# Four gather-and-sum passes written out without loops, waits in groups of four, and a rearranged last stage

### Which function is being tuned?

```python
def _hconv(x, W, b, src, dst, n):
    xt = x @ W
    m = segment_sum(xt[src], dst, n) * Binv[:, None]
    out = segment_sum(m[dst], src, n) * Dinv[:, None]
    return out + b

xn = layernorm(x)
h = prelu(_hconv(xn, W1, b1, src, dst, n), a)
h = prelu(_hconv(h, W2, b2, src, dst, n) + xn, a)
x = x + h + linear_attention(xn)            # 8 heads of 64
xn2 = layernorm(layernorm(x)) * gamma + beta
logits = xn2 @ Wr + br                      # 8 experts, the best 2 of each row
x = x + weighted sum over the 2 experts of gelu(xn2 @ W1[e] + b1[e]) @ W2[e] + b2[e]
```

### What was edited?

- The loops of the passes, of the first sort's columns, of the scatter, of the first normalisation and (on TensorE) of the last stage are written out; semaphores are waited on with constants, and columns of index tiles are named by constants.
- GpSimd takes row numbers straight from the sorted list; ScalarE's copy of them is gone. Each gather waits for the one sum that frees its buffer.
- TensorE waits once for four gathers and once for four one-hots. In passes 2 and 3 the sums are 256 columns wide without the count (the counts of passes 0 and 1 are kept), eight fit in PSUM, and they are handed over in groups of 4; in passes 0 and 1 in groups of 2.
- The rings of the sort's one-hots go from 8 to 16 columns; the first normalisation's stores are waited for by part of the ring instead of by whole turns.
- Last stage: the division by the count comes after the second weights, one norm with both norms' scale folded in takes the place of two, ScalarE applies it, gamma and beta are folded into the experts' weights during pass 3, and loads are double-buffered.

```diff
 def gather_pass(p):
-    with pool.Fori(0, TURNS) as i:
-        for k in range(U):
-            if k % IB == 0:
-                pool.wait_ge(s_idxb[p], i * (U // IB) + (k // IB + 1))
-                pool.wait_ge(s_acc[p], i * U + (k + IB))
-                settle(pool)
-            gp.indirect_dma_start(gbuf[:, k, 0:F], None, tables[p],
-                                  bass.IndirectOffsetOnAxis(idxb[:, k:k + 1], 0)).then_inc(s_g[k], 16)
+    pool.wait_ge(s_idx[p % 2], 1)
+    for c in range(NC):
+        pool.wait_ge(s_acc[p], c + 1)
+        gp.indirect_dma_start(gbuf[:, c % U, 0:F], None, tables[p],
+                              bass.IndirectOffsetOnAxis(idx[p % 2][:, c:c + 1], 0)).then_inc(s_g[c % U // IB], 16)
...
 def add_chunk(p, i, k, block_of):
-    if k % GP == 0:
-        dve.wait_ge(s_mm[p], i * (U // GP) + (k // GP + 1))
+    if k % group(p) == 0:
+        dve.wait_ge(s_mm[p], i * (U // group(p)) + (k // group(p) + 1))
     dve.wait_ge(s_acc[p], i * U + (U + k))
-    a = accs[p % 2][:, ds(block_of[k], 1), :].rearrange("p a f -> p (a f)")
-    TT(a, a, PS[:, 4 + k % AB, 0:FC], ALU.add).then_inc(s_acc[p], 1)
+    a = accs[p % 2][:, ds(block_of[k], 1), 0:width(p)].rearrange("p a f -> p (a f)")
+    TT(a, a, chunk_sum(p, k), ALU.add).then_inc(s_acc[p], 1)
 def one_hot(p, i, k):
-    TS(ohg[:, k % U, :], iota_1[:, :], dl[p % 2][:, ds(i * U + k, 1)], None, ALU.is_equal).then_inc(s_ohg[p], 1)
+    m = TS(ohg[:, k % U, :], iota_1[:, :], dl[p % 2][:, i * U + k:i * U + k + 1], None, ALU.is_equal)
+    if k % IB == IB - 1:
+        m.then_inc(s_ohg[p], 1)
 def acc_pass(p, start, end, body=None):
...
-    with dve.Fori(start, end) as i:
+    for i in range(start, end):
         block_of = block_numbers(p, i)
         for k in range(U):
...
 def product_pass(p, start, end, body=None, columns=False):
-    with pe.Fori(start, end) as i:
+    for i in range(start, end):
         for k in range(U):
-            if p:
-                pe.wait_ge(s_ohg[p], i * U + (k + 1))
-            elif k % 8 == 0:
+            if p == 0 and k % 8 == 0:
                 pe.wait_ge(s_ohg[p], i * 2 + (k // 8 + 1))
-            pe.wait_ge(s_g[k], (i + (p * TURNS + 1)) * 16)
-            if k % GP == 0:
-                pe.wait_ge(s_acc[p], i * U + (U + k + GP - AB))
-            m = MM(PS[:, 4 + k % AB, 0:FC], ohg[:, k, :], gbuf[:, k, :], start=True, stop=True)
-            if k % GP == GP - 1:
+            if p and k % IB == 0:
+                pe.wait_ge(s_ohg[p], i * (U // IB) + (k // IB + 1))
+            if k % IB == 0:
+                pe.wait_ge(s_g[k // IB], (i + (p * TURNS + 1)) * (IB * 16))
+            if k % group(p) == 0:
+                pe.wait_ge(s_acc[p], i * U + (U + k + group(p) - banked(p)))
+            m = MM(chunk_sum(p, k), ohg[:, k, :], gbuf[:, k, 0:width(p)], start=True, stop=True)
+            if k % group(p) == group(p) - 1:
                 m.then_inc(s_mm[p], 1)
...
 # the last stage, on VectorE
-    link(norm(lambda j: accs[1][:, ds(q * G + j, 1), 0:F].rearrange("p a f -> p (a f)"), lambda j: low[:, j, :], s_v1, s_d1, q, n))
-    norm(lambda j: low[:, j, :], lambda j: low[:, j, :], s_v2, s_d2, q, n).then_inc(s_xh, 1)
+    TS(rstd[:, 0, 0:n], mv[:, 0:n, 1], 1.0 + EPS, EPS * EPS, ALU.mult, ALU.add).then_inc(s_v1, 1)
...
+    STT(out=rstd[:, 4, 0:n], in0=mv[:, 0:n, 0], scalar=-1.0, in1=rstd[:, 2, 0:n], op0=ALU.mult, op1=ALU.mult).then_inc(s_v1, 1)
 # and on GpSimd
-    link(gp.tensor_tensor(v, v, fr["gb"][:, 0, :].unsqueeze(1).broadcast_to([P, n, F]), ALU.mult))
-    gp.tensor_tensor(v, v, fr["gb"][:, 1, :].unsqueeze(1).broadcast_to([P, n, F]), ALU.add).then_inc(s_xf, 1)
```

More of the change, by code:

```diff
@@ L74, in gps_layer, with width, banked, group @@
     HALF = P // 2
+    NH = (NB + 1) // 2
     IB = 4
     FC = F + 1
-    AB = 4
-    GP = 2
-    RING = 8
+    RING = 16
+    def width(p):
+        return FC if p < 2 else F
+    def banked(p):
+        return 4 if p < 2 else 8
+    def group(p):
+        return 2 if p < 2 else 4
     SG = 4
-    LEAD = 6
+    LEAD = 8
     OH = 8
@@ L96, in gps_layer @@
     NG = NB // G
+    assert U // IB == ER and OH % IB == 0
     assert NB % R7 == 0 and NB == NG * G + 1 and NG % 2 == 0 and SORT_TURNS % 2 == 0 and HC <= 512
@@ L264, in gps_layer @@
         s_used = sem("s_used")
[L265 to L269, removed]
+        s_stat, s_sd, s_ln, s_xn, s_xtc, s_t1c, s_xpad = [
+            sem(n) for n in ("s_stat", "s_sd", "s_ln", "s_xn", "s_xtc", "s_t1c", "s_xpad")]
+        s_lnd = [sem(f"s_lnd{n}") for n in range(3)]
+        s_g = [sem(f"s_g{k}") for k in range(U // IB)]
+        s_ohg, s_mm, s_acc = [[sem(f"{n}_{p}") for p in range(4)] for n in ("s_ohg", "s_mm", "s_acc")]
         s_zero, s_fin, s_tab = sem("s_zero"), sem("s_fin"), sem("s_tab")
@@ L358, in _ @@
             sp.dma_start(wout_d, ln["woutT"]).then_inc(s_wd, 16)
[L359 to L373, removed]
+            for b in range(NB + 2):
+                if b < NB:
+                    sp.wait_ge(s_xn, b + 1)
+                    sp.dma_start(xn_d[b * P:(b + 1) * P, :], ln["xn"][:, b % R7, :]).then_inc(s_lnd[PART_OF[b % R7]], 16)
+                if b >= 2:
+                    sp.wait_ge(s_t1c, b - 1)
+                    sp.dma_start(tables[0][(b - 2) * P:(b - 1) * P, :], ln["t1"][:, (b - 2) % R7, :]).then_inc(s_lnd[PART_OF[(b - 2) % R7]], 16)
+                if b < NB:
+                    sp.wait_ge(s_xtc, b + 1)
+                    sp.dma_start(xt_d[b * P:(b + 1) * P, :], ln["xt"][:, b % R7, :]).then_inc(s_lnd[PART_OF[b % R7]], 16)
             chunk_blocks(1)
@@ L425, in load @@
             def load(q, par, n):
-                if not (isinstance(q, int) and q == 0):
-                    sp.wait_ge(s_v1, q)
+                if not (isinstance(q, int) and q < 2):
+                    sp.wait_ge(s_v1, q * 2 - 3)
                     settle(sp)
-                sp.dma_start(fo["skip"][:, 0:n, :], rows(skip_d, q * G, n)).then_inc(s_fl, 16)
-                sp.dma_start(fo["resid"][:, 0:n, :], rows(resid_d, q * G, n)).then_inc(s_fl, 16)
+                sp.dma_start(skips[par][:, 0:n, :], rows(skip_d, q * G, n)).then_inc(s_fl[par], 16)
+                sp.dma_start(resids[par][:, 0:n, :], rows(resid_d, q * G, n)).then_inc(s_fl[par], 16)
             def store(q, par, n):
@@ L440, in _ @@
             sp.wait_ge(s_fin, 3 * NR7 + 1)
-            load(0, 0, G)
-            by_group(sp, lambda q, par, n: None, lambda q, par, n: None if n < G else load(q + 1, 1 - par, G if (not isinstance(q, int) or q < NG - 1) else 1),
-                     store)
+            by_group(sp, load, lambda q, par, n: None, store)
             sp.sem_inc(s_yfreed, ER)
@@ new lines, in gather_pass, with scatter @@
+                for c in range(NC):
+                    pool.wait_ge(s_acc[p], c + 1)
+                    gp.indirect_dma_start(gbuf[:, c % U, 0:F], None, tables[p],
+                                          bass.IndirectOffsetOnAxis(idx[p % 2][:, c:c + 1], 0)).then_inc(s_g[c % U // IB], 16)
+            def scatter(i, h):
+                if i:
+                    pool.wait_ge(s_sc[h], i * (U * 16))
+                for c in range((2 * i + h) * U, (2 * i + h + 1) * U):
+                    gp.indirect_dma_start(scattered_d, bass.IndirectOffsetOnAxis(ln["place"][:, c:c + 1], 0),
+                                          ln["edge"][:, c:c + 1], None).then_inc(s_sc[h], 16)
@@ L537, in _ @@
+            pool.wait_ge(s_wkvc, 2)
+            gp.memset(gbuf[:, :, F:FC], 1.0).then_inc(s_zero, 1)
             pool.wait_ge(s_emptied, 16)
             pool.wait_ge(s_places, 1)
[L539 to L542, removed]
+            for i in range(SC_TURNS):
                 for h in range(2):
-                    pool.wait_ge(s_sc[h], i * (U * 16))
-                    scatter(h, i * 2 * U + h * U)
@@ L546, in _ @@
-            link.leave(SC_TURNS - 1)
+                    scatter(i, h)
             for h in range(2):
                 pool.wait_ge(s_sc[h], SC_TURNS * U * 16)
-            pool.wait_ge(s_lnfree, NR7 + 1)
+            for n in range(3):
+                pool.wait_ge(s_lnd[n], NR7 * PART[n] * 48)
             pool.wait_ge(s_wd, 32)
@@ L622, in _, with normalized @@
             act.wait_ge(s_ln, 1)
[L623 to L635, removed]
+            def normalized(b):
+                if b >= R7 and b % R7 in (0, 3, 5):
+                    n = PART_OF[b % R7]
+                    act.wait_ge(s_lnd[n], b // R7 * PART[n] * 48)
+                A(ln["xn"][:, b % R7, :], x_sb[:, b, :], ACT.Identity,
+                  bias=mean_c[:, b:b + 1], scale=rstd_c[:, b:b + 1]).then_inc(s_xn, 1)
+            normalized(0)
+            for b in range(NB + 2):
+                if b + 1 < NB:
+                    normalized(b + 1)
+                act.wait_ge(s_rank, NB + b + 1)
+                if b >= 2:
+                    A(ln["t1"][:, (b - 2) % R7, :], PS[:, 6 + b % 2, 0:F], ACT.Copy).then_inc(s_t1c, 1)
+                if b < NB:
```

(143 more changed lines are left out.)

196 lines of the change are left out of this document (87 added, 109 removed).

### What did one profiled run look like?

The page is one execution under the profiler, slowest core; times in us unless marked ns, Lnnn a source line. Parts: engine busy times, 40 slices in busy tenths (PEclk is TensorE's granted clock), DMA queues, the critical chain, the costliest instruction groups (busy, mean ns, idle before and its releaser), DMA issues.

```text
span 8527.5 us, 93336 instructions
## 1 busy us (share of the span) xinstructions
PE 4631.3 (54%) x16858; PEld 2887.9 (34%) x16859; DVE 3792.6 (44%) x11251; ACT 1384.7 (16%) x4213; POOL 4110.0 (48%) x4256
## 2 busy tenths in 40 slices
PE   3126976666666645545444454444444544454796
PEld 1014533333333323333332233332232333334564
DVE  5105754444444444444445444444433444467323
ACT  0004843333333300000000000000000000000242
POOL 3771034444444455555555466555566666632342
PEclk7558988888888867777776677777666666666898
DMA  2002012222222242222223333333442222231114
GB/s 85 1 21 71 0 42 59 60 61 58 58 59 60 58 111 76 79 76 76 78 76 74 104 111 110 103 108 104 103 143 86 85 84 86 83 74 51 34 62 130
DMA packets 330998, 639.22 MB, mean 75 GB/s; under 512 B 81809, under 2 KB 201445, under 8 KB 330449
## 3 DMA queue, kind: packets, MB, share of 16 engines
q0 software_dynamic: 191808, 490.67, 21.2%
q1 hardware_dynamic: 131396, 140.16, 5.0%
q10 hardware_dynamic: 7756, 7.97, 0.3%
HBM read 551.49 MB, written 87.01 MB: 75 GB/s over the span
## 4 chain that ended last, share of the span: by engine, by line
issue 17%; PE 14%; DVE 11%; DVEq 11%; another core or an unknown queue 1%; DMA 1%; ACT 0%; SPq 0%; POOL 0%; POOLq 0%; ACTq 0%
PE PS L1342 7%; DVE ohg L949 3%; DVE acc L940 3%; DVEq L940 2%; DVEq L938 2%; DVEq L949 2%; PE PS L1483 2%; PE PS L1506 2%; DVEq L931 1%; DVEq L937 1%; PE PS L1463 1%; PE PS L1499 1%; DMA gbuf<-ye_d 1%; PE PS L1407 0%
## 5 line engine op out<-in xcount | busy, mean ns | idle before, releaser
L525 POOL DMA_INDIRECT gbuf<-table,idxb x3520 | 3359.2, 954 | 3016.9 <-ACT idxb L650 1195.5
L1342 PE MATMUL PS<-gbuf,ohg 128*128 128x257 f32 x7040 | 2512.4, 489 | 2940.0 <-issue 1530.3
L1342 PEld LDWEIGHTS PS<-gbuf,ohg 128*128 128x128 f32 x7040 | 1558.8, 240 | 3812.8 <-issue 1904.5
L940 DVE TENSOR_TENSOR acc<-acc,PS 128x257 f32 x3520 | 1498.3, 426 | 3039.0 <-remote 1097.6
L949 DVE TENSOR_SCALAR ohg<-iota,dl 128x128 f32<-128x128 f16 x2664 | 803.9, 309 | 446.8 <-issue 422.4
L1311 PE MATMUL PS<-region 128*128 128x440 f16 x3328 | 826.5, 374 | 0.0
L650 ACT COPY idxb<-idx 128x4 int32 (+1 forms) x884 | 168.0, 190 | 3526.4 <-DVE acc L940 2614.4
L640 ACT ACTIVATE region<-region,acc 128x128 f16<-128x128 f16 x838 | 336.4, 401 | 1267.1 <-DVE region L891 1112.9
L1311 PEld LDWEIGHTS PS<-region 128*128 128x128 f16 x3328 | 348.5, 105 | 320.8 <-issue 76.6
L534 POOL DMA_INDIRECT scattered_d<-acc x384 | 369.8, 963 | 139.3 <-issue 124.9
L890 DVE TENSOR_SCALAR region<-iota_c,acc 128x880 f16<-128x880 f16 x838 | 393.7, 470 | 53.1 <-issue 53.1
(11 more groups left out here) (282 smaller groups left out, 3813.2 us busy)
## 6 DMA issues: line engine op xcount, KB each, us to landing
gbuf<-table,idxb POOLq DMA_INDIRECT x3520
table<-acc SPq DMA_DIRECT2D x21, 896.0 KB, 6.7
region<-xt_d SPq DMA_DIRECT2D x98, 128.0 KB
gbuf<-ye_d SPq DMA_DIRECT2D x12, 1024.0 KB, 7.5
xpad_d<-acc SPq DMA_DIRECT2D x1, 6272.0 KB, 20.7
xn_d<-acc SPq DMA_DIRECT2D x49, 128.0 KB
xt_d<-acc SPq DMA_DIRECT2D x49, 128.0 KB
table<-acc SPq DMA_DIRECT2D x49, 128.0 KB
```

The source lines that it names most:

```text
L525: gp.indirect_dma_start(gbuf[:, k, 0:F], None, tables[p], bass.IndirectOffsetOnAxis(idxb[:, k:k + 1], 0)).then_inc(s_g[k], 16)
L940: TT(a, a, PS[:, 4 + k % AB, 0:FC], ALU.add).then_inc(s_acc[p], 1)
L1342: m = MM(PS[:, 4 + k % AB, 0:FC], ohg[:, k, :], gbuf[:, k, :], start=True, stop=True)
```

### How long did it take before?

| | |
|---|---|
| median of 3 runs | 8,529.2 us |
| profiled execution: time, span | 8,529.2 us, 8,527.5 us |
| granted TensorE clock, mean | 0.745 |
| TensorE busy (matmul, weight load) | 54%, 34% |
| VectorE busy | 44% |
| ScalarE busy | 16% |
| GpSimd busy | 48% |
| DMA, mean over the span | 75 GB/s |

### What was predicted before the run?

The prediction took the four passes, paced by GpSimd's gathers, to bound the kernel: 8,529 - 1,500 (passes) - 85 (last stage) - 40 (front) = 6,904, said as 6,950 us, range 6,700 to 7,450.

### Faster or slower?

Change in run time: -13.5%.

The changed kernel takes 7,382.6 us (median of 8 runs, 7,375.0 to 7,392.9) against 8,544.9 us (8 runs, 8,518.8 to 8,557.2): ratio 0.8645, 95% interval 0.8632 to 0.8657, some 1,160 us less. The profiled executions span 8,527.5 and 7,379.2 us.

| stretch | before, us | after, us | saved |
|---|---|---|---|
| start to first gather | 1,135 | 1,109 | 26 |
| first to last gather (the four passes) | 6,407 | 5,319 | 1,087 |
| last gather to the end | 986 | 951 | 35 |

The account below looks back on a forecast made before the run.

Parts of the forecast that it names:

- the four passes bound the kernel: Whole kernel: first to last gather takes 6,407 us of 8,527, for 3,520 gathers of 1.82 us each.
- GpSimd's spacing of 1.25 us: Four passes: gathers that nothing holds follow every 1.25 us; this sets the pace, 3,520 x 1.25 = 4,400 us.
- VectorE is late because of its loop: Pass loops: once a turn VectorE idles on "issue", 3.91 and 2.43 us before sums of 0.42, read as loop cost.
- The ring of 16 should hide what is left: Four passes with loops written out: the ring hides remaining stalls, 4,905 us against 6,407, 1,500 less.
- the 220 that the prediction had added for pass 0 and the bodies: Passes 0 to 2: 130 us for the second sort's columns in pass 0, 90 for the bodies in passes 1 and 2.
- The 285 us for the changes from pass to pass: Between the four passes: change-overs of about 95 us after each of three passes, 285 us added.
- The last stage, 12 groups at 7.1 us less each, 85 us: Last stage: a group of four blocks falls from 21.1 to 14 us, 12 x 7 = 85 us less.
- The front, 40 us: Ahead of the passes: unrolled first sort and first normalisation run beside other work, 40 us less.
- The way to slower: Written-out passes: unfetched instructions arrive at 3.50 us a chunk, about 14,400 us in all; slower given 0.04.

### Why was the prediction right, and which of its steps were not?

The kernel became 1,160 us faster, 8,545 to 7,383, mainly because the loops of the four passes were written out and because a gather now waits for one sum and not for four. Written out alone, in the kernel before, the passes' loops gave 591 us (8,534 to 7,944). With the waits for four sums put back alone, the changed kernel took 7,644 us, 261 more. The last stage gave 35 us and the stretch ahead of the passes 26. About 250 us are left over. They lie almost wholly in pass 0: with no loops and waits for four sums, that pass takes 1,611 us in the kernel before and 1,374 in the changed one, and the other three passes together are the same within 10 us. The sort's deeper rings, the row numbers that ScalarE no longer copies, fewer waits on TensorE and its higher granted clock there (0.91 against 0.88) are in them and were not tried alone, so the cause of this part stays open. Such parts need not add up. The kernels with all loops of the passes written out, with VectorE's alone, and with plain transfers in pass 3 were measured in one execution each.

The prediction said 6,950 us with a range of 6,700 to 7,450. The direction and the place were right and the range held, by 67 us, but the gain was put 420 us too high. That the range held is partly luck, as one wrong term took back some of another. Step by step:

- That the four passes bound the kernel, and GpSimd's spacing of 1.25 us is their floor: right. Of 1,148 us between the two profiled executions, 1,087 lie in the passes, and unheld gathers are still 1.25 us apart. What held the gathers before was only in part the sum that frees a buffer (803 us in 218 waits); more often it was ScalarE's copy of the row numbers, itself behind the sums (1,196 us in 237).
- That VectorE is late because of its loop (its idle time was "issue"): right in kind, mis-sized. Its register instruction ahead of a sum took up to 1.41 us in the loop and 0.07 at most when written out. But with VectorE's loops alone written out the kernel took 8,293 us, 241 less. The 14.19 us of idle time in pass 0 were marked "remote", a wait for a product, and not "issue". The prediction took one stretch of pass 3, with its waits of 3.91 and 2.43 us, for the whole: of VectorE's idle time ahead of its sums in the kernel before, 1,039 us were "issue" and 1,098 "remote". In pass 0, where the gain was largest (1,911 to 1,315 us), VectorE's loop had not one register instruction over 0.1 us; there, writing out VectorE's loops alone gave 74 us, and the other engines' loops 226 more.
- "The ring of 16 should hide what is left", 1,500 us less in the passes: this step failed; it was 1,087. What was left is not small: 134 times in the 220 turns of the passes a product that TensorE has finished by the trace reaches VectorE over 5 us late, up to 14.5 us. In one such stretch of pass 3 only 8 of the ring's 16 buffers could still be filled, some 10 us, and GpSimd was then held for 4.23 us. 727 us of gaps stay between gathers (191 + 194 + 180 + 162), 507 of them beyond the 220 that the prediction had added for pass 0 and the bodies. In pass 3 the late products even grew, from 2 over 5 us to 59, as they took the place of VectorE's own stalls. For pass 3 it is shown that they cost this time (next point but one); in pass 0, with 10 late ones of 58 us against 191 us of gaps, the gaps must have another cause as well, which stays open (TensorE is busy there for 1,097 of 1,315 us).
- The 285 us for the changes from pass to pass, put at about 95 us each: mis-sized. They took 186 us before (42, 100 and 44) and 165 after. These 120 us too much hid a part of the 507 too little; with the right figure the forecast would have been about 6,830 us.
- The cause of the late products, which the prediction did not have: GpSimd's stream of gathers. With plain transfers from ScalarE at nearly the same pace in pass 3, and the work of TensorE and VectorE alike, no product was late, and the pass took 1,090 us instead of 1,264. And with at most 12 gathers ahead instead of 16 the time stayed at 7,377 us, with the longest lateness of pass 3 at 9.7 us instead of 13.8: most of it ends once GpSimd stops, but 13 of the changed kernel's 134 late products came through while gathers went on. What the run with plain transfers does not tell apart is GpSimd's issuing and the gathers' transfers of single rows.
- The last stage, 12 groups at 7.1 us less each, 85 us: mis-sized, 35. A group of blocks takes 18.3 us and not 14. The second normalisation and GpSimd's two steps of 2.35 us are gone, but ScalarE's step of 2.07 us is new in the chain, and the matmuls stayed: VectorE waits 6.77 us for the logits.
- The front, 40 us: 26.
- The way to slower, that code without loops would be fetched so slowly that every chunk takes 3.5 us: did not happen. The instruction queues moved 3.43 MB in 298 packets instead of 0.42 in 38. The Trainium skill, "Runtime: NRT & Kernel Launch", section "Instruction fetch mechanics", says that the sequencer fetches straight code ahead in blocks of 16 KiB, mostly hidden, and that a branch to what is not at hand stalls. The trace agrees on the first (VectorE's register instructions ahead of the sums take 57 to 70 ns in the changed kernel). Of the second it shows slow instructions in loops, up to 1.41 us, but no repeated fetch: the loops ran 220 turns with 38 packets in the whole execution. What made them slow stays open.

### What carries over to other kernels?

Where one engine feeds others through a ring, look at what a stall ends with: if a product has been recorded as done and its reader is still idle, tuning the reader's own code leaves that wait as it is (with VectorE's loops written out, pass 0 still had 67 late products). Let the producer wait for single buffers, not for groups (261 us here), write out loops that carry register waits (591 us here, for the passes' loops on four engines), and where rows are contiguous or the order allows it, take transfers off GpSimd: in pass 3 that ended the late products and took off 174 us. Before a ring is trusted to hide a stall, compare the longest stall in the trace with what is free in the ring when the stall begins, and not with its whole length: here 16 buffers of 1.25 us are 20 us, but only 8 could still be filled, and in a stall of 13.8 us GpSimd was held for 4.23. A stall that shows in one pass need not be what slows another: look at each pass on its own.

### What did the runs show of the hardware?

- While GpSimd issued indirect gathers 1.25 us apart without a break, and up to 3.4 us beyond in the stretch shown, increments of TensorE's semaphores were recorded up to 14.5 us after the modelled end of the matmul (ended 5807.95, recorded 5822.45 in pass 3 of the changed kernel; GpSimd's last gather ended at 5819.05). It is not only matmuls: in pass 1 of the kernel before, a drain of TensorE begun at 3613.41 was reported at 3629.55, 2.8 us after GpSimd's last gather ended at 3626.72. VectorE's last increments ahead of those two waits were recorded at once (sum ended 5808.57, recorded 5808.59; sum ended 3616.70, recorded 3616.71). Gathers' own completions came in all the while.
- It comes and goes: in pass 0 of the changed kernel, where runs of gathers are mostly 2 to 11 long, products were late 10 times in 440 groups. Why a run starts to hold them back, and by which path, no run here shows. The Trainium skill, "DMA: Bandwidth & Descriptors", section "SWDGE vs HWDGE vs iDMA", says that GpSimd's transfers have their descriptors computed in software and those of ScalarE by fixed hardware. The two runs of pass 3 differ in this, and in that the one takes scattered rows and the other whole blocks; they show 59 late products against none, and not which of the two is behind it.
- Register instructions in VectorE's loops of passes 1 to 3 took 0.70 us each in stretches of mostly 9 to 14 us a turn, and in the loop of pass 0 none was over 0.1 us; in straight code they took 57 ns. Why, no run here shows.
